# A transformer-like block on 8 cores: no V product, Wv applied after the attention, energies on 64x64 tiles, a new order of work

### What is the reference?

```python
g = _gn(x)                       # group norm: 32 groups of two of the 64 embeddings, eps 1e-5, no affine part
q = einsum('bcqd,ed->bcqe', g, Wq) + bq
k = einsum('bcqd,ed->bcqe', g, Wk) + bk
v = einsum('bcqd,ed->bcqe', g, Wv) + bv
energy  = einsum('bcqd,bckd->bcqk', q, k)          # 14 x 14 for each batch and channel
energy1 = einsum('al,bclv->bcav', w_c, energy)     # w_c (14 x 14) mixes the rows
energy1 = layer_norm(energy1) * ln_g + ln_b        # over the last axis, eps 1e-5
att = softmax(energy1 / 8)
out = x + einsum('bcal,bclv->bcav', att, v)
```

### Which lines change?

**V is given up.** Since attention x (x Wv) = (attention x x) Wv, the kernel multiplies the attention with x itself and applies Wv afterwards. For that x is also loaded a second time in another layout, `x_r` (rows on partitions, 32 for each quarter, 1024 columns a pair). The product `attention` (line 641) has 16 products a pair of 128 rows x 64 columns, 112 wide, into `ps_z`, the two elements on the two column halves of the array. ScalarE copies it out as `zs` with the group scale (line 395). Wv is applied in `columns_and_outputs`, in the same stretch as h of a later pair: for each half of the columns two h products (line 685) and two Wv products (line 691), all 64x64 and 448 wide, so that the four together stand on the four quarters of the array.

**Energies** (line 703): 32 products as before, but 64 rows x 60 columns, 56 wide, on the four quarters; the block-diagonal operand with its zeros is gone (`hs` in place of `hbd`, one copy for all 128 partitions), and h and the energies share one PSUM tile `ps_he`. Each product now holds unwanted blocks too, and so the **mixing** (line 668) is four masked products of 128x128, 224 wide, for each pair, in place of two of 448 for a unit.

**Smaller edits.** The columns of x are no longer padded (896 in place of 1024 a pair); the result is one instruction a pair (128x896); the attention moves with four DMAs of 32 rows a unit; the Newton step of the row scale goes from four GpSimd to three VectorE instructions; ScalarE's squared mean becomes a VectorE instruction; a second group matrix gives the moments also for the swapped halves, so the group scale is computed on four columns in place of two. The number of slots of several buffers changes.

**The order** is written anew, as a loop over units, with the outputs ten pairs behind.

```diff
+X_SLOTS = 20
+R_SLOTS = 6
+H_SLOTS = 2
+Z_SLOTS = 2
+W_SLOTS = 8
+RES_SLOTS = 3
...
+        ps_he = psum("ps_he", [P, SIDES, 512])
+        ps_z = psum("ps_z", [P, SIDES, 512])
         ps_m = psum("ps_m", [P, 512])
-        ps_o = psum("ps_o", [P, 2, 512])
+        ps_s = psum("ps_s", [P, 512])
+        ps_o = psum("ps_o", [P, SIDES, 512])
...
+            def load_rows(q):
+                k = q % R_SLOTS
+                after(sp, z_mm, q - R_SLOTS + 1)
+                sp.dma_start(xr[:, k].rearrange("p b i e -> p (b i e)"), x_r[q]).then_inc(xr_loaded[k], DMA)
...
+                for j in range(4):
+                    rows = slice(QUAD * j, QUAD * j + QUAD)
+                    sp.dma_start(att_bd[rows, k, j].rearrange("p n w -> p (n w)"),
+                                 att_t[rows, u % 2].rearrange("p n w -> p (n w)")).then_inc(att_moved[k], DMA)
...
+            for u in UNITS:
+                if unit(u):
                     move_attention(u)
+                if has(2 * u - 4):
+                    store_and_load(2 * u - 4)
+                if has(2 * u + 1):
+                    load_rows(2 * u + 1)
+                if has(2 * u + 2):
+                    load_rows(2 * u + 2)
+                if has(2 * u - 3):
+                    store_and_load(2 * u - 3)
...
+                nc.scalar.activation(en[:, q // UNIT % 2, q % UNIT].rearrange("p b i j s k -> p b (i j s k)"),
+                                     ps_he[:, :, 0:HALF], ACT.Copy).then_inc(en_ready, 1)
...
+                nc.scalar.activation(hs[:, q % H_SLOTS, :, 0:ROWS].rearrange("p (y g) w -> p y g w", y=SIDES),
+                                     ps_he[:, :, 0:HALF].rearrange("p y (g w) -> p y g w", w=ROWS),
+                                     ACT.Identity, bias=h_bias[:, k:k + 1],
+                                     scale=gscale[:, 0, k:k + 1]).then_inc(hs_ready, 1)
...
+                nc.scalar.activation(zs[:, q % Z_SLOTS].rearrange("p (y w) -> p y w", y=SIDES), ps_z[:, :, 0:HALF],
+                                     ACT.Copy, scale=gscale[:, 1, k:k + 1]).then_inc(zs_ready, 1)
...
-                for c in range(2):
-                    nc.vector.scalar_tensor_tensor(
-                        out=res[:, q % RES_SLOTS].rearrange("p (i c w) -> p i c w", c=2, w=DATA)[:, :, c],
-                        in0=ps_o[:, c, 0:HALF].rearrange("p (i w) -> p i w", w=DATA), scalar=o_bias[:, k:k + 1],
-                        in1=columns(q).rearrange("p (i c w) -> p i c w", c=2, w=FOUR)[:, :, c, 0:DATA],
-                        op0=ALU.add, op1=ALU.add).then_inc(res_ready, 1)
+                nc.vector.scalar_tensor_tensor(
+                    out=res[:, q % RES_SLOTS].rearrange("p (y w) -> p y w", y=SIDES),
+                    in0=ps_o[:, :, 0:HALF], scalar=o_bias[:, k:k + 1],
+                    in1=columns(q).rearrange("p (y w) -> p y w", y=SIDES),
+                    op0=ALU.add, op1=ALU.add).then_inc(res_ready, 1)
...
+                if unit(u - 3):
+                    row_scales(u - 3)
+                if has(2 * u):
+                    group_square(2 * u)
+                    group_variance(2 * u)
+                if unit(u - 4):
+                    transpose_attention(u - 4)
+                if unit(u - 3):
+                    maxima(u - 3)
+                if has(2 * u - 12):
+                    result(2 * u - 12)
...
+            def attention(q):
                 u = q // UNIT
                 pe.wait_ge(att_moved[u % BD_SLOTS], moves(u))
-                pe.wait_ge(vs_ready, q + 1)
-                after(pe, res_ready, 2 * q)
+                pe.wait_ge(xr_loaded[q % R_SLOTS], fills(q, R_SLOTS))
+                after(pe, zs_ready, q)
                 for i in range(BLOCKS):
-                    for c in range(2):
-                        for b in range(SETS):
-                            rows = slice(FOUR * c, FOUR * c + DATA)
-                            o = nc.tensor.matmul(ps_o[batch(b), c, i * DATA:(i + 1) * DATA],
-                                                 vs[rows, q % V_SLOTS, b, i],
-                                                 att_bd[rows, u % BD_SLOTS, b, :, q % UNIT, i, 0:ROWS],
-                                                 start=True, stop=True)
-                o.then_inc(o_mm, 1)
+                    at = i % PART * 2 * DATA
+                    for b in range(SETS):
+                        n = (q % UNIT * SETS + b) * BLOCKS + i
+                        z = nc.tensor.matmul(ps_z[other(b), i // PART, at:at + 2 * DATA],
+                                             xr[:, q % R_SLOTS, b, i],
+                                             att_bd[:, u % BD_SLOTS, :, n, 0:ROWS],
+                                             start=True, stop=True)
+                z.then_inc(z_mm, 1)
...
+            def mixing(q):
+                pe.wait_ge(en_ready, q + 1)
+                after(pe, cent_ready, q // UNIT)
+                for j in range(2):
+                    for s in range(PAIR):
+                        m = nc.tensor.matmul(mixed[:, q % UNIT * N:(q % UNIT + 1) * N], part[f"mix{j * PAIR + s}"],
+                                             en[:, q // UNIT % 2, q % UNIT, :, :, j, s].rearrange("p b i k -> p (b i) k"),
+                                             start=j + s == 0, stop=j + s == PAIR)
...
+            def columns_and_outputs(q):
+                o = q - O_GAP
                 if has(q):
-                    v_rows(q)
-                if has(q - O_LAG):
-                    outputs(q - O_LAG)
-                if q % UNIT == 1 and has(q + 3):
-                    group_means(q + 3)
-                if q % UNIT == 0 and has(q + 2):
-                    bias_products(q + 2)
-                if q % UNIT == 0 and unit(u):
-                    mixing(u)
-                if has(q + 1):
-                    h_columns(q + 1)
-                if has(q):
-                    energies(q)
+                    pe.wait_ge(wts_ready, q + 1)
+                    pe.wait_ge(xt_loaded[q % X_SLOTS], fills(q))
+                    after(pe, en_ready, q)
+                if has(o):
+                    pe.wait_ge(zs_ready, o + 1)
+                    after(pe, res_ready, o)
+                for y in range(SIDES):
+                    if has(q):
+                        for b in range(SETS):
+                            h = nc.tensor.matmul(ps_he[batch(b), y, 0:HALF], wts[batch(b), q % W_SLOTS],
+                                                 side_columns(q, y)[batch(b)], start=True, stop=True)
+                        if y == SIDES - 1:
+                            h.then_inc(h_mm, 1)
+                    if has(o):
+                        for b in range(SETS):
+                            p = nc.tensor.matmul(ps_o[batch(b), y, 0:HALF], part["wv"][other(b)],
+                                                 zs[other(b), o % Z_SLOTS, side(y)], start=True, stop=True)
+                        if y == SIDES - 1:
+                            p.then_inc(o_mm, 1)
+
+            def energies(q, r):
+                if r == 0:
+                    pe.wait_ge(hs_ready, q + 1)
+                for i in range(PART * r, PART * r + PART):
+                    for c in range(2):
+                        g = 2 * i + c
+                        for b in range(SETS):
+                            e = nc.tensor.matmul(ps_he[HALF_ROWS * c:HALF_ROWS * c + TALL, b, i * DATA:(i + 1) * DATA],
+                                                 hs[batch(b), q % H_SLOTS, 2 * g:2 * g + 2].rearrange(
+                                                     "p j w -> p (j w)")[:, 0:TALL],
+                                                 columns(q, g * DATA, DATA)[batch(b)], start=True, stop=True)
+                if r == PARTS - 1:
+                    e.then_inc(e_mm, 1)
+
+            for u in UNITS:
+                if has(2 * u - 2):
+                    energies(2 * u - 2, 1)
+                if has(2 * u - 10):
+                    attention(2 * u - 10)
+                if has(2 * u - 1) or has(2 * u - 1 - O_GAP):
+                    columns_and_outputs(2 * u - 1)
+                if has(2 * u - 9):
+                    attention(2 * u - 9)
+                if has(2 * u - 1):
+                    energies(2 * u - 1, 0)
+                    energies(2 * u - 1, 1)
+                if has(2 * u + 2):
+                    group_means(2 * u + 2)
+                if has(2 * u - 2):
+                    mixing(2 * u - 2)
+                if has(2 * u) or has(2 * u - O_GAP):
+                    columns_and_outputs(2 * u)
+                if has(2 * u - 1):
+                    mixing(2 * u - 1)
+                if has(2 * u + 2):
+                    bias_products(2 * u + 2)
+                if has(2 * u):
+                    energies(2 * u, 0)
...
+        rows = np.zeros((pairs, 2, 2, QUAD, SETS, C // 8, EMB), np.float32)
```

(1 more changed line is left out.)

518 lines of the change are left out of this document (228 added, 290 removed).

### What does the profiler show before the change?

The page is one execution under the profiler, slowest core; times in us unless marked ns, Lnnn a source line. Parts: engine busy times, 40 slices in busy tenths (PEclk is TensorE's granted clock), DMA queues, the critical chain, the costliest instruction groups (busy, mean ns, idle before and its releaser), DMA issues.

```text
span 552.9 us, 25306 instructions; the slowest of 8 cores (543.4 to 552.9 us)
## 1 busy us (share of the span) xinstructions
PE 507.1 (92%) x10888; PEld 402.7 (73%) x10888; DVE 316.7 (57%) x711; ACT 322.2 (58%) x545; POOL 270.9 (49%) x428
## 2 busy tenths in 40 slices
PE   1899997999999999999999999999999999999422
PEld 1677776778877788777877788877887778877322
DVE  7334474555666655665566566665567666455541
ACT  1567765566666676666766667666666667664100
POOL 3315644554545555544544555554454555554510
PEclk9999998899999999999999999999999999999655
DMA  7920154355653555544555455544554432222333
GB/s 230 334 76 2 36 149 136 124 152 157 178 173 121 171 167 170 167 142 146 178 177 157 130 170 176 165 150 147 161 179 148 162 113 96 92 95 99 101 113 121
DMA packets 29438, 79.63 MB, mean 144 GB/s; under 512 B 5648, under 2 KB 5648, under 8 KB 29328
## 3 DMA queue, kind: packets, MB, share of 16 engines
q1 hardware_dynamic: 29184, 77.62, 44.7%
q10 hardware_dynamic: 144, 0.41, 0.3%
HBM read 33.96 MB, written 29.36 MB: 115 GB/s over the span
## 4 chain that ended last, share of the span: by engine, by line
PE 89%; issue 2%; SPq 2%; DVE 1%; POOL 1%; DMA 1%; DVEq 0%; POOLq 0%
PE ps_e L675 21%; PE ps_v L612 21%; PE ps_h L664 18%; PE ps_o L627 13%; PE ps_m L654 10%; SPq L247 2%; PE ps_m L646 2%; PE ps_m L639 2%; PE ps_m L647 1%; PE ps_m L640 1%; DVE res L535 1%; DMA att_bd<-att_t 1%; POOL att L312 1%; POOL cg L304 0%; DVE esum L495 0%
## 5 line engine op out<-in xcount | busy, mean ns | idle before, releaser
L372 ACT ACTIVATE hbd<-ps_h,h_bias,gscale 64x896 f32<-64x896 f32 x128 | 139.6, 1091 | 60.5 <-PE ps_h L664 58.8
L535 DVE SCALAR_TENSOR_TENSOR res<-ps_o,o_bias,xt 128x448 f32<-128x448 f32 x128 | 81.5, 678 | 149.8 <-PE ps_o L627 149.8
L675 PEld LDWEIGHTS ps_e<-xt,hbd 128*60 128x60 f32 x4096 | 117.8, 135 | 41.1 <-issue 41.1
L675 PE MATMUL ps_e<-xt,hbd 128*60 128x32 f32 x4096 | 124.9, 220 | 0.0
L612 PE MATMUL ps_v<-wts,xt 64*120 64x64 f32 x2048 | 121.7, 269 | 0.0
L612 PEld LDWEIGHTS ps_v<-wts,xt 64*120 64x120 f32 x2048 | 112.9, 182 | 3.9 <-issue 1.3
L304 POOL TENSOR_TENSOR cg<-cent,g_all 128x448 f32<-128x448 f32 x32 | 36.5, 1142 | 159.4 <-DVE cent L501 159.4
L664 PE MATMUL ps_h<-xt,wts 128*128 128x448 f32 x256 | 111.3, 558 | 0.0
L627 PE MATMUL ps_o<-att_bd,vs 56*64 56x56 f32 x4096 | 80.8, 231 | 27.7 <-DMA att_bd<-att_t 12.4
L627 PEld LDWEIGHTS ps_o<-att_bd,vs 56*64 56x64 f32 x4096 | 71.9, 144 | 33.5 <-DMA att_bd<-att_t 17.3
L381 ACT ACTIVATE vs<-ps_v 120x1024 f32<-120x1024 f32 x64 | 65.6, 1024 | 24.0 <-PE ps_v L612 24.0
(11 more groups left out here) (57 smaller groups left out, 441.4 us busy)
## 6 DMA issues: line engine op xcount, KB each, us to landing
xt<-in_x_t SPq DMA_DIRECT2D x64, 512.0 KB, 5.0
out_t<-res SPq DMA_DIRECT2D x64, 448.0 KB, 2.9
att_bd<-att_t SPq DMA_DIRECT2D x256, 56.0 KB
const<-in_consts ACTq DMA_DIRECT2D x1, 399.0 KB, 7.0
```

Of the source, the lines that this page charges most:

```text
L372: nc.scalar.activation(hbd[batch(b), q % 2, :, b, 0:ROWS].rearrange("p (y h) w -> p y h w", y=SIDES), ps_h[batch(b), :, 0:HALF].rearrange( ...
L535: nc.vector.scalar_tensor_tensor(out=res[:, q % RES_SLOTS].rearrange("p (i c w) -> p i c w", c=2, w=DATA)[:, :, c], in0=ps_o[:, c, 0:HALF] ...
L675: e = nc.tensor.matmul(ps_e[FOUR * c:FOUR * c + TALL, m * WIDE:(m + 1) * WIDE], hbd[:, q % 2, 2 * g + j].rearrange("p b w -> p (b w)")[:, ...
```

### How long did it take before?

| | |
|---|---|
| median of 3 runs | 560.13 us (560.02 to 560.53) |
| the profiled execution, slowest core | span 552.9 us (other cores from 543.4) |
| TensorE matmul busy | 507.1 us (92%) |
| VectorE, ScalarE, GpSimd busy | 316.7 (57%), 322.2 (58%), 270.9 (49%) us |
| moved by DMA | 79.63 MB, mean 144 GB/s |
| the chain that ended last | PE 89% of the span |

### What was expected?

TensorE was taken to bound the kernel. Start 25, four units without attention 49, 28 full units at 13.0 (364) and end 35 gave a span of 473, with 7.2 around it 480 us; range 464 to 530.

### Faster or slower?

New time over old: 0.870, so faster.

The changed kernel takes 487.6 us (median of four runs, 484.4 to 497.9) against 560.3 of the kernel before beside it (560.0 to 564.8). The ratio is 0.870, 95% interval 0.863 to 0.877: faster, by 13%. The forecast was 480, its range 464 to 530. The ratios leave out the executions in the slower of a kernel's two states (one die's cores longer at a lower clock, or a time over 1.5% above the fastest); medians and ranges hold all of them.

The account below looks back on a forecast made before the run.

Parts of the forecast that it names:

- The products: TensorE's work in one full unit: energies, attention, h with Wv, mixing and small products sum to 12.9 us against 15.38.
- The others keep up: Per unit, ScalarE needs 8.4 us and VectorE's cycle is 12.2, both under TensorE's; DMA is no bound.
- The cycle of 12.2: VectorE's unit: 10.4 us of work plus 1.8 standing for GpSimd ahead of `tmax`, under 13.0 by 0.8.
- four first units at 12.3 each: Units before attention begins: chain h, copy, e, copy with two copies uncovered, 49 us in all.
- 7.2 us around the span: Time outside the profiled span, added to 473 to give 480 us.
- the full units: The 28 units with all products, at 13.0 us each: 364 us.
- the DMA share: Data traffic in a full unit: 3.41 MB in 13.0 us, 262 GB/s, a share of about 0.8, not a bound.
- Rival B: Hops or copies 0.2 us longer open at least four covers between TensorE's products: unit 14.0, 513 us; chance 0.17.
- Rival C: TensorE's clock falls under denser streaming: at 0.84 a unit is 15.4 and the time 557 us; chance 0.09.
- Rival D: Long products on TensorE don't overlap on halves and quarters: unit 19.2, 677 us, slower; chance 0.07.

Follow-up runs that it names:

- the run with one half: Changed kernel with both elements' attention products on the same column half, half of z left out: 573.8 us, ratio 1.030 to the kernel before.
- the run with Wv alone: Changed kernel with the Wv products taken out of h's stretch and put behind the next attention or mixing: 599.3 us, ratio 1.074 to the kernel before.
- the mixing on quarters: Changed kernel with mixing on four 32x32 diagonal tiles, sixteen instructions a pair in place of eight: 477.3 us, ratio 0.858 to the kernel before.
- the version with the bias products later: Changed kernel with mixing on 32x32 tiles, later power, separate att_bd clearing, and bias products behind the next unit's first attention: 474.8 us, ratio 0.851.
- the run without rows: Changed kernel loading x's second layout for the first six pairs only, later pairs reusing those stale rows: 478.2 us, ratio 0.858 to the kernel before.

### Why was the prediction right, and where it missed?

- **The products**, the heart of it: sum 12.9, measured 12.97 on an undisturbed core. Energies 1.03 against 1.08, attention 1.68 against 1.65, h with Wv 1.66 against 1.61, mixing 1.62 and 1.71 against 1.6. Energies and attention rested on reading the overlap of the quarters out of the earlier trace rows by the starts; the run with one half and the run with Wv alone show the overlaps of attention and of h with Wv by taking them away; that of the energies has only its price, 1.03.
- **The others keep up**: ScalarE's copies have the lengths taken (1098 for 1091, 917 for 917), the result 1145 for 1158. The power at 128x4 takes 1030 ns where 701 was taken (between its bounds), so VectorE stands 2.06 us and not 1.8 ahead of `tmax`. That costs nothing while TensorE needs 12.97. The cycle of 12.2 that the prediction put just under it is not the one that the runs found: with the mixing on quarters the unit stopped at 12.37, but by TensorE's wait for `gshift`, a path that the prediction did not cost.
- **Missed: four first units at 12.3 each, 49.** They took 55.2 on core 6 and 50.7 on core 3. The step failed in the clock: h at 28.06 takes 3.27, the energies at 25.06 1.91 and the mixing at 35.31 3.19, about twice the middle, and at 49.82 the mixing is 1.62. On core 3 only h is that long. A unit at full clock without attention takes 12.04, so the chain was right and the clock of its first 4 to 16 us wrong. The row of before read for this time, 1.95 against 1.88, gave no hint of it. Its first h did, 3.19 at 17.38 and 1.61 at 23.37; but there TensorE streams from 17.38 on without a gap, and in the changed kernel the bare copies of h and of the energies stand between its first products. That these gaps keep the clock down for longer is argued, not shown by a run.
- **Missed: 7.2 us around the span.** Every run of the changed kernel has 1.8 or 1.9 between its slowest core's span and its time, and so have the executions of the kernel before beside the experiments (553.07 and 551.3). The median before (560.1) and the profiled span (552.9) were then hardly of one execution; by the same 1.9 the profiled one took about 554.8. The step took the difference of a median and a span of another execution. This took back most of the 6 us of the step above, and the full units, at 360.5 for 364, another 3.5; that the total came within 2% owes something to both.
- **Missed: nothing was put down for stalls.** They cost 11.1 us on the slowest core here, and the slowest of eight cores, which sets the time, was one with stalls in every profiled run of these products with their full traffic. The prediction costed the DMA share (0.8 forecast, 0.78 to 0.88 measured by stretch) only as bandwidth and as the landings of data, which did hold: no product waited for `xr` or `att_bd`. It left out that the instructions come through the same engines.
- **Rival B**, thin covers: nine waits for copies, none in the middle. It did not happen here, but in the version with the bias products later it did, 31 times.
- **Rival C**, the clock: the middle of an undisturbed core is granted 1.00, with TensorE streaming all the time, so its unit of 15.4 did not come. What the changed kernel lost to the clock in the middle came at 0.50 and with a stop of TensorE. The Trainium skill ("TensorE: Matmul & The Clock Gate", Part 1) states a peak-current limit that holds a die at 13/16 of the clock once three of its cores run dense matmuls. In no run here does it show: the records of the granted clock hold 1.00 and 0.50 alone, on every core of every profiled run, so that the 0.84 and 0.98 of the earlier trace rows are means of the two.
- **Rival D**, no overlap: excluded by the trace, and the runs that make it true give its price: attention in turns costs 86 us; h and Wv in turns 112, part of which is the order around them.

What remains open: why a packet of instructions begins late at one place and not at another under the same mean share, and whether the rate of instructions or the shape of the bursts sets the count. That the stalls are late instructions is shown by their places, a grid of 16 KB of TensorE's list, and by their ends behind the landings; that the data traffic makes them late, by the run without rows, in which they vanish, and by the kernel before with more traffic, in which they appear. A run that changes the instruction traffic alone was not made. The Trainium skill ("Runtime: NRT & Kernel Launch", Instruction fetch mechanics) describes a refill in blocks of 16 KiB over the sequencer's own DMA queue, at a cost "mostly hidden". The packets of 16 KB and the some 250 instructions between them agree; the cost, 5 us of stops on one core of the changed kernel and up to 31 in the kernel before with more traffic, does not.

### What carries over to other kernels?

Where small products run on parts of the array, read from the starts in the timeline how many run at once and price new shapes by columns over the number of parts in use; then fill each stretch so that all parts have work, as Wv beside h does. When TensorE is the bound and an edit adds traffic, cost the traffic for the instruction stream too: look for "issue" in the middle of a stretch and for doubled lengths behind it, core by core, and count the instructions from one stop to the next. And when a bound falls, look at once for the cycle just under it: some 1.5 us off the two mixings of a unit gave 0.6 us a unit.
